# A channel-attention and quantised feed-forward layer: stage one's fill and end in another order

## The diff under test

The loops over blocks are written out for the first and the last blocks, in another order. In the fill, ScalarE takes `exponentials(1)` ahead of `normalise(2)`, of which GpSimd does two tiles; VectorE does the first five `w1` maxima later; the row `bp` comes by a transfer instead of a matmul. In the steady blocks `rank_terms(b+1)` stand inside `value_product(b)`, behind its first two tiles, and the constant row is copied by ScalarE and added to by GpSimd (VectorE before). `weighted` scales four heads in one instruction. At the end `rank_terms(7)` come ahead of `constant_sums(6)`, GpSimd scales the last exponentials (VectorE before), `turn_weights(7)` stands between two tiles of `value_product(6)`, and two of the eight pieces of `w1` are rounded by ScalarE into 16-bit integers and converted by VectorE.

```diff
             def load_w2(q):
-                if q < PIECES - 1:
+                if q < PIECES - 2:
...
+            sp.dma_start(bpt, rows[:, 2 * D:3 * D].to_broadcast([P, D])).then_inc(b2_in, 16)
             load_cT(0)
-            load_w1(0)
-            load_w1(1)
             load_k(2)
             load_x(3)
             load_cT(1)
-            load_w1(2)
+            load_w1(0)
+            load_w1(1)
...
# GpSimd
             def weighted(b):
-                for j in range(2 * NH):
-                    nc.gpsimd.tensor_scalar(E_sb[:, j, :], E_sb[:, j, :], rw[:, j:j + 1], 1.0,
-                                            ALU.mult, ALU.mult).then_inc(en_done, 1)
+                for g in range(2):
+                    E = E_sb[:, NH * g:NH * g + NH, :]
+                    factors = rw[:, NH * g:NH * g + NH].rearrange("p (h e) -> p h e", e=1).to_broadcast([P, NH, P])
+                    nc.gpsimd.tensor_tensor(E, E, factors, ALU.mult).then_inc(en_done, NH)
+            def constant_bias(b):
+                pool.wait_ge(scaled, 2 * NH + 3)
+                pool.wait_ge(copied_c, b + 1)
+                nc.gpsimd.tensor_tensor(c_sb, c_sb, bpt, ALU.add).then_inc(row_done, 1)
+            def normalise(b, tiles):
...
+            rstd_x(0)
+            key_sum(0)
+            rstd_x(1)
+            key_sum(1)
+            pool.wait_ge(en_done, 8)
+            key_sum(2)
+            constant_bias(0)
+            rstd_x(2)
+            normalise(2, range(2, NT))
+            weighted(1)
+            for b in range(1, B + 1):
                 if b + 2 < B:
                     rstd_x(b + 2)
+                if b < B - 1:
+                    key_rows(b + 1)
+                if b < B - 2:
+                    constant_bias(b)
+                if b + 2 < B:
+                    key_sum(b + 2)
...
+                if b < B - 1:
+                    weighted(b + 1)
...
# ScalarE
+            def round_w1(q):
+                act.wait_ge(w1_step, 4 * NH + 4)
+                nc.scalar.activation(w_rounded[:, 2 * q * PW:2 * q * PW + PW], w_stage[:, q * PW:q * PW + PW],
+                                     ACT.Copy, scale=ISW1).then_inc(w1a_step, 1)
...
+            weights_out(0, range(1))
+            left_rows(1)
+            weights_out(0, range(1, 2))
+            local_out(0)
+            exponentials(1, range(2))
+            constant_copy(0)
+            exponentials(1, range(2, 2 * NH))
+            normalise(2)
+            squares(0, range(NT))
+            for b in range(1, B - 2):
                 weights_out(b)
-                if 1 <= b < B - 1:
-                    key_copy(b + 1)
-                if b + 1 < B:
-                    left_rows(b + 1)
                 local_out(b)
-                if b + 2 < B:
-                    normalise(b + 2)
+                key_copy(b + 1)
+                left_rows(b + 1)
+                constant_copy(b)
+                normalise(b + 2)
+                exponentials(b + 1)
...
# VectorE
+            for b in range(1, B - 2):
+                statistics(b + 2)
+                columns(b + 1)
+                products(b + 1)
+                w1_max([2 * b - 2])
+                value_weights(b)
+                largest_square(b - 1)
+                w1_max([2 * b - 1])
+                scores(b + 1)
+                add_product(b, range(NT - 1))
+                reciprocals(b + 1)
+                add_product(b, range(NT - 1, NT))
...
# TensorE
             def gram(b, tiles):
-                    if h % 2 == 0:
-                        wait(pe, x2_done, 4 * (b - 2) + h // 2 + 1)
+                wait(pe, x2_done, 4 * (b - 2) + 2)
...
             def value_product(b):
+                tile(0, True)
+                tile(1, True)
+                if 0 < b < B - 2:
+                    rank_terms(b + 1)
+                pe.wait_ge(row_done, b + 1)
...
+                for i in range(NT):
+                    mm = nc.tensor.matmul(PS[:, OUT_BANK[i], :], first_row[32 * i:32 * i + 32, :],
+                                          c_sb[32 * i:32 * i + 32, :], start=(i >= 2), stop=(i < 2), skip_group_check=True)
+                    if i < 2:
+                        mm.then_inc(o_done, 1)
+                tile(2, False).then_inc(o_done, 1)
+                if b == B - 2:
+                    turn_weights(B - 1)
+                tile(3, False).then_inc(o_done, 1)
...
+            gram(0, range(2))
+            key_sums(0)
+            gram(0, range(2, NT))
+            turn_columns(0)
+            occupy(2)
+            rank_terms(0)
+            gram(1)
+            turn_weights(0, range(NH))
+            key_sums(1)
+            turn_weights(0, range(NH, 2 * NH))
+            turn_columns(1)
+            occupy(2)
+            rank_terms(1)
+            constant_sums(0)
+            value_product(0)
+            for b in range(1, B - 2):
+                gram(b + 1)
+                turn_weights(b)
+                key_sums(b + 1)
+                turn_columns(b + 1)
+                constant_sums(b)
+                value_product(b)
+            key_sums(B - 1)
+            gram(B - 1)
+            turn_weights(B - 2)
+            turn_columns(B - 1)
+            pe.wait_ge(w1_step, 4 * NH + 1)
+            across(6, W1MAX).then_inc(w1_all, 1)
+            rank_terms(B - 1)
+            constant_sums(B - 2)
+            value_product(B - 2)
+            constant_sums(B - 1)
+            value_product(B - 1)
```

More of the change, by code:

```diff
@@ L197, in gated_xattn_ffn @@
         bn_done, aggr_done, ln_step, nmr_done = (sem(n) for n in ("bn_done", "aggr_done", "ln_step", "nmr_done"))
+        qv_done, qp_done, copied_c = (sem(n) for n in ("qv_done", "qp_done", "copied_c"))
         q_done, ks_step, g_done, sk_done, rh_done = (sem(n) for n in
@@ L249, in loads, with scalar_rows @@
             return 16 * (b // 2) + 16
+        def scalar_rows(b):
+            return 2 * b + 2 if b <= 2 else 4 * b - 2
         def wait(eng, semaphore, n):
@@ L384, in _ @@
                 load_cT(b)
-                if b == 2:
-                    load_w1(3)
+                if b < 4:
+                    load_w1(b)
             for q in range(PIECES):
@@ L512, in weighted @@
                 pool.wait_ge(rw_done, b + 1)
-                for j in range(2 * NH):
-                    nc.gpsimd.tensor_scalar(E_sb[:, j, :], E_sb[:, j, :], rw[:, j:j + 1], 1.0,
-                                            ALU.mult, ALU.mult).then_inc(en_done, 1)
+                for g in range(2):
[7 more added lines that the diff above has]
+            def normalise(b, tiles):
+                pool.wait_ge(nmr_done, b + 1)
+                pool.wait_ge(g_done, b - 1)
+                for i in tiles:
+                    nc.gpsimd.tensor_scalar(q_sb[b % 2][:, i].rearrange("p h d -> p (h d)"), X[:, b, i, :], rstd1[:, i:i + 1],
+                                            nmr1[:, i:i + 1], ALU.mult, ALU.add).then_inc(qp_done, 1)
             def rstd_out(b):
@@ L636, in squares, with constant_copy, weights_out @@
                                          accum_out=ssq[:, t:t + 1]).then_inc(sq_done, 1)
-            def weights_out(b):
+            def constant_copy(b):
+                act.wait_ge(c_done, b + 1)
+                wait(act, o_done, 4 * b)
+                nc.scalar.activation(c_sb, psC, ACT.Copy).then_inc(copied_c, 1)
+            def weights_out(b, sets=range(2)):
                 act.wait_ge(t_done, b + 1)
                 wait(act, c_done, b)
-                for g in range(2):
+                for g in sets:
                     nc.scalar.activation(Tn_sb[:, NH * g:NH * g + NH, :], psT[:, NH * g:NH * g + NH, :],
@@ L668, in normalise, with exponentials @@
                 wait(act, g_done, b - 1)
-                for i in range(NT if b > 1 else 2):
+                for i in range(NT if b > 2 else 2):
                     nc.scalar.activation(q_sb[b % 2][:, i].rearrange("p h d -> p (h d)"), X[:, b, i, :], ACT.Identity,
                                          scale=rstd1[:, i:i + 1], bias=nmr1[:, i:i + 1]).then_inc(q_done, 1)
-            def exponentials(b):
+            def exponentials(b, heads=range(2 * NH)):
                 wait(act, t_done, b)
                 wait(act, rz_done, b)
-                for j in range(2 * NH):
+                for j in heads:
                     act.wait_ge(s_done, 8 * b + j + 1)
@@ L704, in _ @@
                                      ACT.Copy).then_inc(scaled, 1)
-            act.wait_ge(spread_done, 3)
-            nc.scalar.activation(bpt, psC, ACT.Copy, scale=tg[:, 0:1]).then_inc(scaled, 1)
-            for b in range(B):
+            left_rows(0)
+            normalise(1)
+            exponentials(0)
+            act.wait_ge(b2_in, 16)
+            act.wait_ge(tanh_ready, 1)
+            nc.scalar.activation(bpt, bpt, ACT.Copy, scale=tg[:, 0:1]).then_inc(scaled, 1)
+            weights_out(0, range(1))
[8 more added lines that the diff above has]
+            for b in range(1, B - 2):
```

(101 more changed lines are left out.)

114 lines of the change are left out of this document (38 added, 76 removed).

## The program it belongs to

```python
# stage one: 4 heads of 128 channels, attention over channels, twice (global, local weights)
q = layernorm(x)                                   # k = v = ctx
scores = einsum('bhdn,bhen->bhde', qh, kh) * 512 ** -0.5   # qh = q*wq+bq, kh = ctx*wk+bk
att    = einsum('bhde,bhen->bhdn', softmax(scores), vh)    # vh = ctx*wv+bv
x = x + tanh(g_xattn) * (2.0 * (att_global + att_local) * wp + bp)
# stage two
y = layernorm(x);  yq, sy = quantise(y);  w1q, s1 = quantise(w1)    # one scale per tensor
h = gelu((yq @ w1q.T + b1) * (s1 * sy))
hq, sh = quantise(h);  w2q, s2 = quantise(w2)
x = x + tanh(g_ffn) * (hq @ w2q.T + b2) * (s2 * sh)
```

## Baseline

| | before |
|---|---|
| median of 3 runs | 364.02 us |
| the runs | 363.95, 364.02, 510.05 us |
| span of the profiled execution | 361.8 us |
| PE / DVE / ACT / POOL busy | 97 / 89 / 79 / 41% |
| chain that ended last: PE / DVE / ACT / POOL | 63 / 19 / 8 / 5% |

### Its profile

The page is one execution under the profiler, slowest core; times in us unless marked ns, Lnnn a source line. Parts: engine busy times, 40 slices in busy tenths (PEclk is TensorE's granted clock), DMA queues, the critical chain, the costliest instruction groups (busy, mean ns, idle before and its releaser), DMA issues.

```text
span 361.8 us, 6566 instructions
## 1 busy us (share of the span) xinstructions
PE 349.2 (97%) x2360; PEld 237.2 (66%) x2360; DVE 323.6 (89%) x618; ACT 287.1 (79%) x493; POOL 148.9 (41%) x202
## 2 busy tenths in 40 slices
PE   8989989999999998999999999999999999999995
PEld 2656767887886885554434444444548888888884
DVE  3599999999999978999996967988779999999996
ACT  1376879889886975879789898989799999999520
POOL 2645578778789791069637246540000000000000
PEclk9899999999999999999999999999999999999999
DMA  7999998576312363767679992300292999995226
GB/s 225 371 407 403 395 322 280 200 221 224 119 18 101 119 218 130 321 261 311 285 296 364 339 402 97 111 5 3 101 391 84 361 419 423 427 423 220 89 117 234
DMA packets 25843, 88.97 MB, mean 246 GB/s; under 512 B 2449, under 2 KB 14225, under 8 KB 17362
## 3 DMA queue, kind: packets, MB, share of 16 engines
q1 hardware_dynamic: 25152, 88.09, 64.0%
q10 hardware_dynamic: 658, 0.46, 0.5%
HBM read 57.08 MB, written 31.46 MB: 245 GB/s over the span
## 4 chain that ended last, share of the span: by engine, by line
PE 63%; DVE 19%; ACT 8%; POOL 5%; issue 4%; DVEq 0%; ACTq 0%; POOLq 0%
PE PS L1565 20%; PE PS L1520 15%; PE PS L1395 6%; PE PS L1334 6%; DVE hmax L1112 6%; ACT ring L767 5%; PE PS L1518 4%; PE PS L1319 3%; DVE hmax L897 2%; PE PS L1376 2%; PE PS L1343 2%; DVE ring L1081 2%; PE PS L1355 2%; POOL ring L533 2%; POOL w1q L535 1%
## 5 line engine op out<-in xcount | busy, mean ns | idle before, releaser
L747 ACT ACTIVATE ring<-PS,bias,sc 128x512 f32<-128x512 f32 x128 | 98.9, 779 | 16.5 <-PE PS L1518 4.5
L1112 DVE TENSOR_REDUCE hmax<-ring 128x1 f32<-128x2048 f32 x30 | 66.5, 2271 | 2.7 <-ACT ring L747 2.7
L767 ACT ACTIVATE ring<-ring,sc 128x2048 int16<-128x2048 f32 x29 | 55.6, 1987 | 0.0
L1520 PE MATMUL PS<-mid,w1q 128*128 128x512 bf16 x256 | 55.4, 379 | 0.0
L1518 PE MATMUL PS<-mid,w1q 128*128 128x512 bf16 x244 | 53.7, 379 | 0.5 <-DVE mid L1099 0.5
L1520 PEld LDWEIGHTS PS<-mid,w1q 128*128 128x128 bf16 x256 | 25.0, 98 | 30.2
L1518 PEld LDWEIGHTS PS<-mid,w1q 128*128 128x128 bf16 x244 | 23.6, 98 | 28.8 <-ACT ring L747 0.9
L1565 PE MATMUL PS<-w2q,ring 128*128 128x256 f16 x336 | 39.0, 273 | 0.0
L1242 DVE SCALAR_TENSOR_TENSOR X<-PS,sc,X 128x512 f32<-128x512 f32 x48 | 35.6, 753 | 0.0
L1565 PEld LDWEIGHTS PS<-w2q,ring 128*128 128x128 f16 x336 | 32.9, 98 | 4.0
L1395 PEld LDWEIGHTS PS<-w2q,ring 128*128 128x128 f32 x256 | 29.2, 192 | 6.7 <-issue 6.7
(11 more groups left out here) (157 smaller groups left out, 634.6 us busy)
## 6 DMA issues: line engine op xcount, KB each, us to landing
spilled_hidden<-ring SPq DMA_DIRECT2D x20, 1024.0 KB, 4.5
ring<-spilled_hidden SPq DMA_DIRECT2D x20, 1024.0 KB, 8.7
ring<-in_ctxT SPq DMA_DIRECT2D x8, 1024.0 KB, 4.8
ring<-in_ctx SPq DMA_DIRECT2D x8, 896.0 KB, 9.1
X<-in_x SPq DMA_DIRECT2D x7, 1024.0 KB, 9.5
out<-X SPq DMA_DIRECT2D x7, 1024.0 KB, 9.3
ring<-in_w1T SPq DMA_DIRECT2D x4, 1024.0 KB, 13.1
ring<-in_w2T SPq DMA_DIRECT2D x8, 512.0 KB, 3.5
```

What stands on the lines that cost most here:

```text
L747: nc.scalar.activation(ring[:, s * CH + c, (h % CH) * N:(h % CH + 1) * N], PS[:, hidden_bank(s, h), :], ACT.Gelu, scale=SC1, bias=bias1[:, ...
L767: nc.scalar.activation(ring16[:, s * CH + c, 0:CW], ring[:, s * CH + c, :], ACT.Copy, scale=ISH).then_inc(hy_done, n)
L1112: V.tensor_reduce(hmax[:, bass.ds(CH * g + c, 1)], ring[:, s * CH + c, :], AX.X, ALU.max, apply_absolute_value=True).then_inc(hm_done, 1)
L1520: mm = nc.tensor.matmul(hidden.rearrange("p (i t w) -> p i t w", i=NT, t=NT), w, turned_block(g, k), start=(k == 0), stop=(k == NH - 1))
```

## Timing with the edit

Change in run time: -0.2%.

| | before, run beside it | changed |
|---|---|---|
| median of 19 runs each | 364.17 us | 363.33 us |
| ratio to before, 95% interval | | 0.998 [0.997, 0.9989] |
| span of the profiled execution | 361.8 us | 361.4 us |
| PE / DVE / ACT / POOL busy | 97 / 89 / 79 / 41% | 96 / 88 / 80 / 42% |
| first matmul of stage two, in the trace | 138.92 us | 138.14 us |

One of the 19 runs of the kernel before took 510.05 us; the ratio leaves it out. The change gains 0.8 us where 3.8 were forecast. Stage two follows whole: its first matmul stands 0.78 us earlier. So the account is closed inside stage one, and it falls into three stretches.

A forecast was written before the change was run, and what follows sets the result against it. TensorE was taken to set the time in stage one's steady blocks, with gains only where it waits, in fill and end: 364.0 - 2.5 + 1.4 - 2.7 = 360.2 us, between 355.5 and 364.8.

The forecast's parts named there:

- Fill: Stage one's start: second block's exponentials taken first bring its turned weights from 42.37 to near 40 us, 2.5 us gained.
- Steady blocks: Stage one's middle: scores and evictions behind the rank terms make TensorE wait 0.3 to 0.4 us in four blocks, 1.4 us lost.
- End: Last channel products to last value product's end: 25.5 us, 21 of it TensorE's work; overlapped exponentials, scaling and turning gain 2.7 us.
- GpSimd's shorter rounding: End of stage one: GpSimd quantises one piece less afterwards, counted within the 2.7 us gained, without a size of its own.
- The rival named for slower: Stage one: ScalarE and GpSimd overfilled, five blocks each grow 1.5 us, fill gains only 1, near 368 us; over 2% slower 0.04.

## Review

### Why the prediction was wrong

The forecast was 360.2 us: 364.0 less 2.5 in the fill, plus 1.4 in the steady blocks, less 2.7 at the end. Measured were 363.33 us, 0.2% under the kernel before (ratio 0.998, interval 0.997 to 0.9989). The three terms by the trace are -2.5, +1.6 and +0.2.

- **Fill, forecast 2.5 us gained: right, and for the reason given, though one row was misread.** The exponentials of the second block stood behind the third block's normalising on ScalarE; taken first, they let the fourth block's channel products start at 50.59 us and not at 53.13. With only that order put back they started at 54.26 us, and the kernel took 366.85 us. Of these 3.67 us 1.4 were a lower granted clock (0.58 from 43.5 to 46 us, behind a wait of TensorE of 1.68 us), and 2.3 the order. The forecast let the turned weights start at 42.37 us; that was the last of their four pairs, the first started at 40.43 and each of the others waited for GpSimd's scaling. They end 1.4 us earlier in the changed kernel, and the other 1.1 us come mostly from what the forecast did not count: a wait of 0.79 us ahead of the rank terms and one of 0.24 us ahead of the row terms are gone as well. That the two add up to the forecast is in part luck.

- **Steady blocks, forecast 1.4 us lost: right in mechanism, and the size in part by luck.** The forecast was that scores and evictions, now behind rank terms that stand inside the value product, free the banks too late for the next channel products. TensorE does stand 0.29 us ahead of them in four blocks, just under the 0.3 to 0.4 forecast. What was not foreseen is that the channel products behind such a wait take 3.82 us and not 3.57; against it, value product, rank and row terms take 0.09 us less than before. That makes a block of 13.88 us where it was 13.44, and 1.56 us over the four blocks up to the last. With the rank terms moved ahead of the value product the wait and the longer channel products went together, but terms and value product then took 6.14 us instead of 5.69, and the kernel took 363.75 us. With the steady blocks as before (and five of the weight maxima cut to one column) and fill and end as changed, the kernel took 360.79 us, ratio 0.9909: the blocks are then as long as before, 53.80 us over the stretch where the change has 55.35.

- **End, forecast 2.7 us gained: this step failed, and it is nearly the whole miss** (2.9 of 3.0 us). The stretch from the last block's start to stage two's first matmul went from 32.00 to 32.20 us. With the whole end put back as before the kernel took 363.52 us (ratio 0.9982), the same as with the new end. Three faults lie in the step:
  - It ended the sum where TensorE ends the last value product, as if stage two hung on that. It hangs on VectorE's evictions of the last block and ScalarE's squares behind them: from the first eviction to GpSimd's last product for the scale it is 7.21 us before, 7.21 changed and 7.22 with the old end in the changed kernel. TensorE's 0.9 us shrank to 0.17 at that first eviction, because the row terms now stand behind two tiles and the first two tiles are handed over only behind them. With the row terms behind the first tile, and the reductions moved out of the way of the first two evictions, GpSimd's last product came 0.43 us earlier in the trace while TensorE's last tile ended as late as without that edit. (The time, 362.86 us, does not resolve so little.)
  - Even TensorE's own gain was sized too large: 2.7 us forecast, 0.9 measured. Of the waits that stay in the stretch the forecast named the one for the merged weights (1.00 us). It missed 0.88 us for an eviction, since the last constant sums write the bank that the block before evicts last, and 0.62 us for the left rows of the rank terms. With a bank of their own for these sums the 0.88 us fell to 0.28, and the first quantised piece of stage two came 0.6 us earlier in the trace; the time, 362.72 us, does not resolve it.
  - It took a gain for GpSimd's shorter rounding. GpSimd waited 0.39 us for VectorE at the end of the kernel before, though the chain of waits runs over its rounding. The idle time in the timeline says who was last; the chain named the other of two that came close together.

  Against these, VectorE now stands 0.46 us ahead of the first quantised piece where it stood almost nothing before (0.37 us lost behind GpSimd's product). What causes that was not found. With the new end behind the old steady blocks it is not there, and the stretch then took 31.73 us: even so the new end gains only 0.27.

- **The rival named for slower**, that ScalarE and GpSimd no longer fit a block and each grows by 1.5 us, did not occur: a block grew by 0.44 us, and what it waited for was VectorE's scores and evictions behind the rank terms.

So the main cause of the small result: TensorE's 0.9 us at the end are off the path, of which 0.17 reach the first eviction and none stage two, and the new steady blocks give back 1.6 of the fill's 2.5 us. Open is what makes VectorE's 0.46 us.

### What to carry to other kernels

Before work on the last engine is counted as gain, follow the end from the event that releases the next stage: here the evictions of the last block, with 7.21 us from the first of them to the scale (7.65 where the later ones lagged), which TensorE's order reaches only through the tiles that are handed over first. A wait in a chain of waits is checked against the idle time of the engine that the chain names: an engine that itself idles 0.39 us just then does not set the end. And an order that gains once, in the fill, is worth less than it seems when the loop pays for it in each block.

### What the runs showed of the hardware

Four matmuls over 32 rows each (32x512, f32), one behind the other, took 1.07 us together; one of them alone between other matmuls took 1.05 us. With one row term behind each of the four tiles of the last value product TensorE's work grew by 3.2 us in this way (4.23 us for the four against 1.07). The Trainium skill says on its page "TensorE: Matmul & The Clock Gate", section "Part 3: Packing small matmuls — row/col tiling", that matmuls on different groups of 32 rows run at the same time in the array, so that a pack of them lasts hardly longer than one. By that rule, the trace agrees: 1.07 us for four against 1.05 for one.

A short wait of TensorE cost more than itself: the channel products behind 0.29 us of idle time took 3.82 us, those behind 0.06 us 3.81, and in the steady blocks those that followed without a gap 3.57 to 3.59. A gap is not the only thing that does this: the last block's, behind its key sums without a gap, took 3.78.

A longer wait was followed by a lower clock. In the kernel with the old end but with the row terms behind the wait for the merged weights, TensorE stood 1.86 us, and in the stretch behind that wait the granted clock was lower, by one row of the table of stretches of that kernel (columns: window; its length; busy time of PE, PEld, DVE, ACT, POOL; granted clock; DMA share; GB/s):

```profile
118.00:123.00 5.00, 5.00 (x38) 4.90 (x34) 2.20 (x7) 3.71 (x17) 1.72 (x2) 0.75 0.67 211
```

0.75 of the full clock is a mean over the two levels, 1.2 and 2.4 GHz (from 118 to 120 us it was 0.50, the lower level), and there the 32 matmuls of a value product took 4.95 us and not 3.81. In the kernel before the granted clock was 1.00 from 117 to 121 us. With the second block's exponentials put back behind the normalising, a wait of 1.68 us was followed by a granted clock of 0.58 from 43.5 to 46 us.
